# A fused attention and int8 FFN kernel: some waits and instructions of its loop in another order

## The chip, the cores and the metric

The kernel runs on one core of a Trainium2 chip. The metric is the device time of one execution in microseconds (us); several executions are timed, and their median is compared.

## The reference, cut to what matters

Four sequences of 512 tokens with 256 features. Attention has 32 heads of 64 over 8 key and value heads (4 query heads to each group), with rotary embedding and a causal mask; the FFN is one int8 product with a scale for each token.

```python
def attn(x, Wq, Wk, Wv, Wo):          # H, KVH, D = 32, 8, 64
    q, k = apply_rope(heads(x @ Wq), pos), apply_rope(heads(x @ Wk), pos)
    k, v = repeat(k, 4), repeat(heads(x @ Wv), 4)
    scores = where(causal, q @ k.T / sqrt(D), finfo.min)
    return (softmax(scores) @ v) @ Wo
def ffn(x, weight, w_scale, bias):
    scale = maximum(max(abs(x)), 1e-7) / 127
    q = int8(clip(round(x / scale), -128, 127))
    return float16(int32(q @ weight.T) * scale * w_scale + bias)
x = x + attn(layernorm(x), Wq, Wk, Wv, Wo)
x = x + ffn(layernorm(x), weight, w_scale, bias)
```

## The kernel before

The work is a loop of 32 passes, `s` = 0 to 31, one for each pair of a batch (`s // 8`) and a key and value head (`s % 8`). A pass treats 4 heads times 4 tiles of 128 queries. The query tiles are taken in the order 0, 3, 2, 1 (index `v`), and for each `v` the causal blocks of 128 keys, 10 blocks `t` in all. A preamble up to about 65 us normalises the tokens, makes the transposed input `xT` and all values, and the FFN of a batch runs inside the passes of the next one (the last batch's FFN is a tail behind the loop).

There is no planner. The order of every engine's instructions is written out by hand in one list for each engine, and engines meet only in semaphores. An engine that waits holds back everything that stands behind in its list.

Precision comes from splitting each operand in a high part and the rest, the low part. So the queries of pass `s`, two tiles `j` = 0 and 1 with two heads each, travel like this:

1. TensorE: `project(s, j)` (helper line 621), two passes ahead. ScalarE: `keep_raw(s, j)` (L956) takes it from PSUM into `raw[j]`; it waits until `keep_low` of the pass before has read that buffer.
2. SyncE: `swap_halves(s, j)` (L302), 4 DMAs. GpSimd: `rotate_first`, `rotate_second`, `rotate_sum` (L438, L444, L452).
3. ScalarE: `keep_high(s, j)` (L985) writes the high half, counted in `hi_kept`. GpSimd: `keep_low(s, j)` (L490) waits for that and writes the low half, counted in `lo_kept`.
4. SyncE: `place_queries(s, j)`, 4 DMAs of 128 KB into `qT`: 2 of the high half (L336), 2 of the low half (L340). Each adds 16 to `q_placed[j]`.
5. TensorE: `scores(s, 0)` (L717 to L719) waits for 64 on both `q_placed` (L714). It stands near the end of pass `s - 1`, behind `project(s + 1, 1)` and `turn_output(s - 1, 2)`, and ahead of the last two `attend`.

Keys go the same way, for two passes at once in even passes (`project_keys`, `keep_raw_keys`, `swap_key_halves`, the three `rotate_keys_...`, `keep_high_keys`, `keep_keys_low`, `place_keys`); in odd passes these functions return at once.

The scores of a pass are 11 groups `a` in three PSUM banks; group `a` waits until the exponentials of the group three before it are done (L708). VectorE takes the maxima (`maxima`, L1349), ScalarE the exponentials (`exponentials`, L1017, with a read of the accumulator behind each). `turn(s, t)` (L732) transposes four heads of a block and waits until all four exponentials of its `v` are done; groups 1 to 4 are the four heads of `v` = 1, group 5 to 8 those of `v` = 2. `keep_probT` (L1029, ScalarE) and `keep_probT_low` (L1338, VectorE) split the result, `attend` (L748) multiplies it by the values. `normalise_output`, `turn_output` (L796), `keep_oT` and `keep_oT_low`, `out_product` (L621) and `add_product` bring it through Wo into the residual.

Wo is loaded in 8 chunks of 256 rows. In odd passes up to 5, ScalarE's `keep_wo(c)` (L942) and GpSimd's `keep_wo_low(c)` (L496, waits for `wo_hi`) split chunks `s + 1` and `s + 2`. In GpSimd's list (L570 to L594) both stand behind `rotate_sum(s+1, 1)` and ahead of `keep_low(s + 1, 1)`.

The FFN of a finished batch, from pass 8 on, by `s % 8`: GpSimd's `done_rstd` at 1, `normalise_done` (L546) of two tiles each at 1 and 3, `scale_inputs` (L554) at 2 and 4, `add_bias` and `add_residual` at 5 and 7. At 3 to 6 one tile each goes through TensorE's `turn_quant` (L771), VectorE's `keep_quant` (L1428), TensorE's `ffn_product` (L785, waits for `qT_kept`) and VectorE's `scale_product`.

Of the kernel before, what the change touches and what calls it, by code (L numbers as in the profile page):

```python
# [49 lines left out]
def attention_ffn_kernel(nc: bass.Bass, x: bass.AP, w_group: bass.AP, w_value: bass.AP, w_out: bass.AP,  # L50
# [9 lines left out]
    with ctx:  # L60
# [137 lines left out]
        def tile_no(s, j):  # L198
            return s * QUERY_PAIRS + j
# [60 lines left out]
        def biased_tiles(s):  # L260
            return tiles_of(s, {5: (0, 1), 7: (2, 3)})
# [3 lines left out]
        def _(sp):  # L265
# [61 lines left out]
            def place_queries(s, j):  # L327
                if not inside(s):
                    return
                if s == 1:  # L330
                    sp.wait_ge(q_placed[1 - j], 64)
                    sp.wait_ge(q_placed[j], 64)
                q_hi, q_lo = query_parts(s, j)
                sp.wait_ge(hi_kept, tile_no(s, j) + 1)
                for a in range(2):
                    sp.dma_start(qT[s % 2][0:64, 2 * j + a, :].bitcast(f32),  # L336
                                 q_hi[64 * a:64 * a + 64, :].bitcast(f32)).then_inc(q_placed[j], 16)
                sp.wait_ge(lo_kept, tile_no(s, j) + 1)
                for a in range(2):
                    sp.dma_start(qT[s % 2][64:128, 2 * j + a, :].bitcast(f32),  # L340
                                 q_lo[64 * a:64 * a + 64, :].bitcast(f32)).then_inc(q_placed[j], 16)

            def store_tile(f):
                if f is None:
# [40 lines left out]
        def _(pool):  # L385
# [75 lines left out]
            def rotate_keys_second(s):  # L461
                m = key_pair_at(s)
                if m is None:
                    return
                pool.wait_ge(swapped[KEYS], m * 64 + 64)
                nc.gpsimd.tensor_tensor(swp[KEYS][:, :], swp[KEYS][:, :], sin[:, :], ALU.mult).then_inc(keys_second, 1)
# [103 lines left out]
            for s in range(STEPS):  # L570
                keep_low(s + 1, 0)
                rotate_first(s + 1, 1)
                rotate_second(s + 1, 1)
                rotate_sum(s + 1, 1)
                rotate_keys_first(s + 2)
                rotate_keys_second(s + 2)
                if s % 2 == 1:
                    keep_wo_low(s + 1)
                    keep_wo_low(s + 2)
                done_rstd(s)  # L580
                for f in biased_tiles(s):
                    add_bias(f)
                    add_residual(f)
                keep_low(s + 1, 1)
                rotate_keys_sum(s + 2)
                for f in normalised_tiles(s):
                    normalise_done(f)
                scale_inputs(scaled_tiles(s))
                keep_keys_low(s + 2)
                split_group_weights(s + 3)  # L590
                load_group_weights(s + 5)
                rotate_second(s + 2, 0)
                rotate_first(s + 2, 0)
                rotate_sum(s + 2, 0)  # L594
# [9 lines left out]
        def _(pe):  # L604
# [246 lines left out]
            for s in range(STEPS + 1):  # L851
                turn(s, 0)
                scores(s, 4)
                scores(s, 5)
                project_keys(s + 2)
                turn_output(s - 1, 3)
                scores(s, 6)
                turn(s, 1)
                attend(s, 0)
                turn(s, 2)  # L860
                out_product(s - 1, 3)
                turn_quant(done_tile(s))
                scores(s, 7)
                turn(s, 3)
                scores(s, 8)
                ffn_product(done_tile(s))
                scores(s, 9)
                turn_output(s, 0)
                turn(s, 4)
                project(s + 2, 0)  # L870
                scores(s, 10)
                turn(s, 5)
                attend(s, 1)
                attend(s, 2)
                attend(s, 3)
                attend(s, 4)
                turn(s, 6)
                out_product(s, 0)
                turn_output(s, 1)
                turn(s, 7)  # L880
                attend(s, 5)
                attend(s, 6)
                turn(s, 8)
                out_product(s, 1)
                attend(s, 7)
                turn(s, 9)
                project(s + 2, 1)
                turn_output(s, 2)
                scores(s + 1, 0)
                attend(s, 8)  # L890
                attend(s, 9)
                scores(s + 1, 1)
                scores(s + 1, 2)
                out_product(s, 2)
                scores(s + 1, 3)
# [9 lines left out]
        def _(act):  # L905
# [207 lines left out]
            for s in range(STEPS + 1):  # L1113
                if s == STEPS:
                    root(3, slice(LOOP_TILES, LAST_TILE))
                exponentials(s, 1, 0)
                exponentials(s, 1, 1)
                keep_probT(s, 0)
                exponentials(s, 1, 2)
                exponentials(s, 1, 3)  # L1120
                keep_high(s + 1, 0)
                keep_oT(s - 1, 3)
                keep_raw_keys(s + 2)
                if s % 2 == 1:
                    keep_wo(s + 1)
                keep_probT(s, 1)
                keep_probT(s, 2)
                exponentials(s, 2, 0)
                exponentials(s, 2, 1)
                if s % 2 == 1:  # L1130
                    keep_wo(s + 2)
                exponentials(s, 2, 2)
                keep_probT(s, 3)
                keep_probT(s, 4)
                exponentials(s, 2, 3)
                keep_raw(s + 2, 0)
                keep_oT(s, 0)
                exponentials(s, 3, 0)
                exponentials(s, 3, 1)
                keep_high(s + 1, 1)  # L1140
                keep_probT(s, 5)
                keep_probT(s, 6)
                exponentials(s, 3, 2)
                keep_oT(s, 1)
                exponentials(s, 3, 3)
                keep_probT(s, 7)
                keep_high_keys(s + 2)
                keep_probT(s, 8)
                round_tile(done_tile(s + 1))
                keep_probT(s, 9)  # L1150
                to_whole(done_tile(s + 1))
                if s == STEPS:
                    root(4, slice(LAST_TILE, TOK_TILES))
                keep_oT(s, 2)
                keep_raw(s + 2, 1)
                for h in range(GROUP_HEADS):
                    exponentials(s + 1, 0, h)
# [7 lines left out]
        def _(dve):  # L1165
# [286 lines left out]
            for s in range(STEPS + 1):  # L1452
# [18 lines left out]
                normalise_output(s, 0)  # L1471
                keep_probT_low(s, 2)
                batch_statistics(s, 0)
                keep_quant(done_tile(s))
                maxima(s, 7)
                maxima(s, 8)
                scale_product(done_tile(s))
                keep_probT_low(s, 3)
# [95 lines left out]
```

## Time and profile before

| | |
|---|---|
| time, 3 runs | 816.96 us median, 816.79 to 819.13 |
| profiled execution | 819.13 us, its span 817.3 us |
| mean granted TensorE clock | 0.984 of full |
| TensorE matmuls (PE) | 770.8 us busy, 94% of the span |
| TensorE weight loads (PEld) | 650.5 us, 80% |
| VectorE (DVE) | 630.8 us, 77% |
| ScalarE (ACT) | 628.8 us, 77% |
| GpSimd (POOL) | 572.7 us, 70% |

The span runs from the first to the last instruction of the profiled execution; its time is a little longer. Busy shares are averages over stages with different limits. Matmuls are pipelined and their ends are modelled, so a busy PE is not PE at its peak. In rows of instructions the first number is the start in us from the span's start, the second the time taken; instructions of one line that follow each other are merged (x4), and a bracket gives the idle time of the engine just before it and what ended it. SP is SyncE, its queue SPq.

### The profile page before, as it was taken

The page shows a single profiled execution, that of the slowest core. Times are in us where ns is not written, and L with a number is a line of the kernel's source. Part 1 is how long each engine was busy: PE and PEld are TensorE (multiplying, and loading weights), DVE is VectorE, ACT ScalarE, POOL GpSimd, SP SyncE. Part 2 cuts the span into 40 slices and gives each one's busy share as a digit, 9 for nine tenths or more (in the row PEclk, how much of TensorE's full clock was granted, in tenths as well). Part 3 has the DMA queues.
Part 4 walks back from the last instruction along what each step waited for, and adds up shares of the span by engine and source line. Part 5 has one row for each costly group of instructions (what it writes and reads, how often), then busy time and mean ns, then how long its engine had stood idle before and what let it go on. Part 6 is the DMA issues. An engine that isn't in the chain of part 4 may idle for free.

```text
span 817.3 us, 23731 instructions
## 1 busy us (share of the span) xinstructions
PE 770.8 (94%) x8390; PEld 650.5 (80%) x8390; DVE 630.8 (77%) x1392; ACT 628.8 (77%) x1733; POOL 572.7 (70%) x527
## 2 busy tenths in 40 slices
PE   4799999999999999999999999999999999999982
PEld 3578888888888888888888888888888888888761
DVE  5757877777778878887778887877778787778884
ACT  4478888787777888788778888788778877787762
POOL 4466868776767876877786886877886887775403
PEclk9899999999999999999999999999999999999995
DMA  7254545564554444554654454554644544454300
GB/s 254 58 123 97 127 114 134 127 144 101 128 124 105 114 113 103 127 118 99 142 124 103 107 122 101 126 121 99 142 119 98 114 112 107 92 109 101 79 1 26
DMA packets 56996, 91.02 MB, mean 111 GB/s; under 512 B 12592, under 2 KB 19248, under 8 KB 56880
## 3 DMA queue, kind: packets, MB, share of 16 engines
q1 hardware_dynamic: 53808, 79.02, 42.0%
q0 software_dynamic: 3072, 10.49, 4.8%
q8 instruction: 69, 1.13, 0.6%
q14 instruction: 47, 0.39, 0.2%
HBM read 16.06 MB, written 2.10 MB: 22 GB/s over the span
## 4 chain that ended last, share of the span: by engine, by line
PE 69%; DVE 10%; ACT 7%; issue 6%; DMA 5%; SPq 4%; ACTq 0%; DVEq 0%
PE x_bank L621 20%; PE t_bank L732 13%; PE o_bank L748 10%; PE s_bank L717 9%; PE s_bank L718 7%; DMA qT<-wv 4%; PE s_bank L719 3%; DVE probT L1338 3%; ACT prob L1017 3%; SPq L302 2%; PE t_bank L621 2%; PE ot_bank L796 2%; DVE o_norm L1373 1%; SPq L336 1%; DVE neg_max L1349 1%
## 5 line engine op out<-in xcount | busy, mean ns | idle before, releaser
L1017 ACT ACTIVATE prob<-s_bank,neg_max 128x384 f32<-128x384 f32 (+3 forms) x512 | 266.0, 530 | 65.2 <-DVE neg_max L1349 65.1
L1349 DVE TENSOR_REDUCE neg_max<-s_bank 128x1 f32<-128x384 f32 (+3 forms) x352 | 215.9, 636 | 62.3 <-PE s_bank L719 58.8
L1338 DVE SCALAR_TENSOR_TENSOR probT<-t_bank,probT 128x512 f16<-128x512 f32 x320 | 215.5, 682 | 29.2 <-ACT probT L1029 28.4
L1029 ACT ACTIVATE probT<-t_bank 128x512 f16<-128x512 f32 x320 | 189.2, 600 | 46.9 <-PE t_bank L732 40.9
L732 PE MATMUL t_bank<-ident,prob 128*128 128x128 f32 x1280 | 199.3, 278 | 4.8 <-DVE probT L1338 1.4
L717 PE MATMUL s_bank<-kT,qT 128*128 128x384 f32 (+3 forms) x512 | 193.6, 379 | 5.2 <-DMA qT<-wv 2.6
L490 POOL TENSOR_TENSOR wv<-raw,wv 128x512 fp32r<-128x512 f32 x62 | 79.5, 1282 | 134.7 <-ACT wv L985 134.7
L718 PE MATMUL s_bank<-kT,qT 128*128 128x384 f32 (+3 forms) x512 | 164.7, 322 | 0.0
L732 PEld LDWEIGHTS t_bank<-ident,prob 128*128 128x128 f32 x1280 | 136.4, 141 | 14.2 <-issue 7.2
L748 PE MATMUL o_bank<-value,probT 128*128 128x64 f16 x3840 | 138.4, 193 | 0.0
L748 PEld LDWEIGHTS o_bank<-value,probT 128*128 128x128 f16 x3840 | 130.0, 98 | 2.5
L621 PE MATMUL x_bank<-xT,wg 128*128 128x512 f32 x468 | 128.8, 411 | 1.0 <-DVE xT L1248 1.0
L621 PE MATMUL x_bank<-wo,oT 128*128 128x256 f32 x768 | 123.3, 296 | 1.5 <-DVE oT L1384 1.5
L719 PE MATMUL s_bank<-mask,ident_b 128*128 128x128 bf16 x512 | 118.0, 230 | 0.0
L717 PEld LDWEIGHTS s_bank<-kT,qT 128*128 128x128 f32 x512 | 99.7, 195 | 13.6 <-ACT prob L1017 6.9
L1017 ACT ACTIVATION_READ_ACCUMULATOR prob<-s_bank,neg_max 128x1 f32 x512 | 106.3, 208 | 0.0
L621 PEld LDWEIGHTS x_bank<-wo,oT 128*128 128x128 f32 x768 | 100.0, 191 | 5.0 <-DVE oT L1384 5.0
L718 PEld LDWEIGHTS s_bank<-kT,qT 128*128 128x128 f32 x512 | 97.8, 191 | 1.6
L719 PEld LDWEIGHTS s_bank<-mask,ident_b 128*128 128x128 bf16 x512 | 49.4, 96 | 60.9 <-issue 55.4
L621 PEld LDWEIGHTS x_bank<-xT,wg 128*128 128x128 f32 x468 | 83.1, 191 | 15.5 <-POOL wg L424 1.4
L452 POOL TENSOR_TENSOR raw<-raw,swp 128x512 f32<-128x512 f32 x64 | 82.0, 1282 | 10.0 <-DVE raw L1264 3.1
L444 POOL TENSOR_TENSOR swp<-swp,sin 128x512 f32<-128x512 f32 x64 | 82.4, 1288 | 8.5 <-DMA swp<-raw 7.8
(121 smaller groups left out, 980.8 us busy)
## 6 DMA issues: line engine op xcount, KB each, us to landing
qT<-wv SPq DMA_DIRECT2D x248, 128.0 KB, 2.4
swp<-raw SPq DMA_DIRECT2D x320, 64.0 KB, 2.1
kT<-key_pair SPq DMA_DIRECT2D x128, 128.0 KB, 2.4
wg_raw<-in_w_group POOLq DMA_DIRECT2D x16, 384.0 KB, 4.6
wg_raw<-in_w_group POOLq DMA_DIRECT2D x16, 256.0 KB, 4.1
resid<-in_x SPq DMA_DIRECT2D x4, 512.0 KB, 9.0
out<-resid SPq DMA_DIRECT2D x16, 128.0 KB, 2.2
wo_stage<-in_w_out SPq DMA_DIRECT2D x4, 256.0 KB, 2.9
```

Source lines behind the costliest of these rows:

```text
L444: nc.gpsimd.tensor_tensor(swp[j][:, :], swp[j][:, :], sin[:, :], ALU.mult).then_inc(rope_second, 1)
L452: nc.gpsimd.tensor_tensor(raw[j][:, :], raw[j][:, :], swp[j][:, :], ALU.add).then_inc(rope_done, 1)
L621: last = nc.tensor.matmul(out_ap, left(a, k), right(b, k), start=(k == 0 and (a, b) == (HI, HI)), stop=(k == n - 1 and (a, b) == (LO, HI)))
L717: nc.tensor.matmul(bank, q, kT[s % 2][:, HI, 0:n], start=True, stop=False)
L718: nc.tensor.matmul(bank, q, kT[s % 2][:, LO, 0:n], start=False, stop=False)
L719: last = nc.tensor.matmul(bank[:, i * P:n], ident_b[:, :], mask[:, :], start=False, stop=True)
L732: last = nc.tensor.transpose(t_bank[B % TURN_BANKS][:, h * P:(h + 1) * P], prob[:, B % PROBS, h, :], ident[:, :])
L748: last = nc.tensor.matmul(o_bank[:, h * HEAD_DIM:(h + 1) * HEAD_DIM], probT[B % TURNED][:, a, h, :], value[:, c, b * Q_TILES + k, g * HEAD ...
L1017: nc.scalar.activation(prob[:, slot:slot + blocks, h, :], s_bank[G % SCORE_BANKS][:, at * n:(at + 1) * n].rearrange("p (k n) -> p k n", n= ...
L1029: nc.scalar.activation(turned_half[B % TURNED][HI], t_bank[B % TURN_BANKS][:, :], ACT.Copy, scale=PROB_SCALE).then_inc(probT_hi, 1)
L1338: nc.vector.scalar_tensor_tensor(out=turned_half[B % TURNED][LO], in0=t_bank[B % TURN_BANKS][:, :], scalar=PROB_SCALE, in1=turned_half[B % ...
L1349: nc.vector.tensor_reduce(neg_max[:, s % 2, u:u + len(heads)], s_bank[G % SCORE_BANKS][:, 0:len(heads) * n].rearrange("p (h n) -> p h n", ...
```

## The change

Nothing is computed otherwise; only the order of instructions and waits differs.

- SyncE, `place_queries`: it waits for `lo_kept` at its start and no longer for `hi_kept`, and issues its four DMAs as high, low, high, low.
- GpSimd: the keys' sum, `normalise_done` and `scale_inputs` stand ahead of `keep_low(s + 1, 1)`, the normalisations also ahead of `add_bias` and `add_residual` (they never fall into one pass).
- TensorE and VectorE: `scores(s, 7)` stands ahead of `turn_quant`, and `maxima(s, 7)` ahead of `keep_quant`.
- ScalarE: `keep_high(s + 1, 0)` stands ahead of `exponentials(s, 1, 3)`; in odd passes `keep_wo(s + 2)` stands behind `keep_high_keys`, and no longer between the exponentials of `v` = 2.

```diff
             def place_queries(s, j):
                 if not inside(s):
                     return
+                sp.wait_ge(lo_kept, tile_no(s, j) + 1)
                 if s == 1:
                     sp.wait_ge(q_placed[1 - j], 64)
                     sp.wait_ge(q_placed[j], 64)
                 q_hi, q_lo = query_parts(s, j)
-                sp.wait_ge(hi_kept, tile_no(s, j) + 1)
                 for a in range(2):
-                    sp.dma_start(qT[s % 2][0:64, 2 * j + a, :].bitcast(f32),
-                                 q_hi[64 * a:64 * a + 64, :].bitcast(f32)).then_inc(q_placed[j], 16)
-                sp.wait_ge(lo_kept, tile_no(s, j) + 1)
-                for a in range(2):
-                    sp.dma_start(qT[s % 2][64:128, 2 * j + a, :].bitcast(f32),
-                                 q_lo[64 * a:64 * a + 64, :].bitcast(f32)).then_inc(q_placed[j], 16)
+                    h = 2 * j + a
+                    rows = slice(64 * a, 64 * a + 64)
+                    sp.dma_start(qT[s % 2][0:64, h, :].bitcast(f32), q_hi[rows, :].bitcast(f32)).then_inc(q_placed[j], 16)
+                    sp.dma_start(qT[s % 2][64:128, h, :].bitcast(f32), q_lo[rows, :].bitcast(f32)).then_inc(q_placed[j], 16)
...
                 rotate_keys_first(s + 2)
                 rotate_keys_second(s + 2)
+                rotate_keys_sum(s + 2)
                 if s % 2 == 1:
                     keep_wo_low(s + 1)
                     keep_wo_low(s + 2)
                 done_rstd(s)
+                for f in normalised_tiles(s):
+                    normalise_done(f)
                 for f in biased_tiles(s):
                     add_bias(f)
                     add_residual(f)
+                scale_inputs(scaled_tiles(s))
                 keep_low(s + 1, 1)
-                rotate_keys_sum(s + 2)
-                for f in normalised_tiles(s):
-                    normalise_done(f)
-                scale_inputs(scaled_tiles(s))
                 keep_keys_low(s + 2)
...
                 out_product(s - 1, 3)
+                scores(s, 7)
                 turn_quant(done_tile(s))
-                scores(s, 7)
                 turn(s, 3)
...
                 exponentials(s, 1, 2)
+                keep_high(s + 1, 0)
                 exponentials(s, 1, 3)
-                keep_high(s + 1, 0)
                 keep_oT(s - 1, 3)
...
                 exponentials(s, 2, 1)
-                if s % 2 == 1:
-                    keep_wo(s + 2)
                 exponentials(s, 2, 2)
...
                 keep_probT(s, 7)
                 keep_high_keys(s + 2)
+                if s % 2 == 1:
+                    keep_wo(s + 2)
                 keep_probT(s, 8)
...
                 batch_statistics(s, 0)
+                maxima(s, 7)
                 keep_quant(done_tile(s))
-                maxima(s, 7)
                 maxima(s, 8)
```

## Rows read from the trace of the kernel before

**Rows 1.** The chain that ended last: shares of the span by engine.

```profile
PE 69%; DVE 10%; ACT 7%; issue 6%; DMA 5%; SPq 4%; ACTq 0%; DVEq 0%
```

**Rows 2.** Sum over 31 stretches, first scores of pass to pass: us, busy times.

```profile
sum 715.79, PE 703.81 PEld 598.79 DVE 565.37 ACT 576.17 POOL 537.92; mean PE 22.70 PEld 19.32 DVE 18.24 ACT 18.59 POOL 17.35
```

**Rows 3.** Instructions in order of time, TensorE, pass 5: the next pass's first scores.

```profile
193.88 0.30 PE L717 MATMUL s_bank<-kT,qT 128*128 128x128 f32 x1 [0.37 <-DMA qT<-wv]
```

**Rows 4.** The same view, SyncE's queue, pass 5: `place_queries(6, 1)`.

```profile
187.78 1.23 SPq L336 DMA_DIRECT2D qT<-wv  x2
189.05 1.25 SPq L340 DMA_DIRECT2D qT<-wv  x2
```

**Rows 5.** The instructions of line 340 over the whole run: issue to landing.

```profile
DMA to landing us min/median/max: 2.2/2.4/4.1
```

**Rows 6.** In order of time, ScalarE, pass 5: `keep_wo(7)`, `keep_high(6, 1)`, `keep_probT(5, 7)`.

```profile
181.39 0.66 ACT L942 ACTIVATE wo<-ffn_rows 128x512 fp32r<-128x512 f32 x1
...
186.41 0.64 ACT L985 ACTIVATE wv<-raw 128x512 fp32r<-128x512 f32 x1
...
190.39 0.60 ACT L1029 ACTIVATE probT<-t_bank 128x512 f16<-128x512 f32 x1 [0.38 <-PE t_bank L732]
```

**Rows 7.** In order of time, GpSimd, pass 5: `keep_wo_low(7)`, `keep_low(6, 1)`.

```profile
184.97 1.28 POOL L496 TENSOR_TENSOR wo<-ffn_rows,wo 128x512 fp32r<-128x512 f32 x1
187.13 1.29 POOL L490 TENSOR_TENSOR wv<-raw,wv 128x512 fp32r<-128x512 f32 x1 [0.88 <-ACT wv L985]
```

**Rows 8.** Two stretches of the preamble: us, busy times, granted clock, DMA share, GB/s.

```profile
22.90:29.76 6.86, 5.03 (x44) 3.64 (x43) 4.41 (x14) 4.14 (x9) 4.61 (x5) 0.74 0.22 50
29.76:36.58 6.82, 6.82 (x27) 5.50 (x28) 4.71 (x19) 1.85 (x4) 1.90 (x2) 0.76 0.36 77
```

**Rows 9.** In order of time, TensorE, preamble: six matmuls of 512 columns, twice.

```profile
29.94 2.91 PE L621 MATMUL t_bank<-wv,xT 128*128 128x512 f32 x6
...
44.07 1.63 PE L621 MATMUL t_bank<-wv,xT 128*128 128x512 f32 x6
```

**Rows 10.** Who waited for whom: us in total, times, longest.

```profile
POOL wv L490 <- ACT wv L985: 134.7, 59, 7.1
```

**Rows 11.** In order of time, GpSimd, pass 9: `keep_low(10, 1)`, two `normalise_done`.

```profile
279.80 1.28 POOL L490 TENSOR_TENSOR wv<-raw,wv 128x512 fp32r<-128x512 f32 x1
281.08 2.44 POOL L546 TENSOR_SCALAR value<-resid,mean_var,rstd 128x256 f32<-128x256 f32 x2
```

**Rows 12.** In order of time, TensorE, pass 9: the next pass's first scores.

```profile
285.81 0.30 PE L717 MATMUL s_bank<-kT,qT 128*128 128x128 f32 x1 [0.23 <-DMA qT<-wv]
```

**Rows 13.** In order of time, SyncE's queue, pass 15: `place_queries(16, 1)`, high halves.

```profile
418.95 1.23 SPq L336 DMA_DIRECT2D qT<-wv  x2
```

**Rows 14.** In order of time, GpSimd, pass 15: `keep_low(16, 1)`.

```profile
418.29 1.29 POOL L490 TENSOR_TENSOR wv<-raw,wv 128x512 fp32r<-128x512 f32 x1 [0.41 <-ACT wv L985]
```

**Rows 15.** In order of time, VectorE, pass 12: `keep_quant`, then maxima 7 and 8.

```profile
343.09 0.28 DVE L1428 TENSOR_SCALAR value<-ot_bank 128x256 bf16<-128x256 bf16 x1
343.29 1.01 DVE L1349 TENSOR_REDUCE neg_max<-s_bank 128x1 f32<-128x384 f32 x2
```

**Rows 16.** In order of time, TensorE, pass 12: `ffn_product`.

```profile
343.43 0.39 PE L785 MATMUL x_bank<-fwT,value 128*128 128x256 bf16 x2 [0.18 <-DVE value L1428]
```

**Rows 17.** In order of time, ScalarE, pass 1: `exponentials(1, 1, 3)`, `keep_high(2, 0)`.

```profile
86.48 0.69 ACT L1017 ACTIVATE prob<-s_bank,neg_max 128x512 f32<-128x512 f32 x1
...
87.16 0.62 ACT L985 ACTIVATE wv<-raw 128x512 fp32r<-128x512 f32 x1
```

**Rows 18.** In order of time, TensorE, pass 1: `turn(1, 1)`, `turn(1, 2)`, `out_product(0, 3)`.

```profile
87.32 0.66 PE L732 MATMUL t_bank<-ident,prob 128*128 128x128 f32 x4
...
88.16 0.63 PE L732 MATMUL t_bank<-ident,prob 128*128 128x128 f32 x4
88.72 0.98 PE L621 MATMUL x_bank<-wo,oT 128*128 128x256 f32 x6
```

**Rows 19.** In order of time, TensorE, pass 6: `turn(6, 1)`.

```profile
201.86 0.61 PE L732 MATMUL t_bank<-ident,prob 128*128 128x128 f32 x4
```

## The prediction, made before the changed kernel was run

> **What bounds the kernel now.** I read three kinds of view: the chain that ended last, the busy times by stage, and the order in time of each engine around one pass of the loop. The chain gives TensorE 69% of the span; the rest is VectorE 10%, ScalarE 7%, DMAs 5%, SyncE's queue 4% [rows 1]. Cut at the first scores of each pass, the 31 stretches from 55.5 to 771.3 us add up to 715.79 us, with TensorE busy in 703.81: 12.0 us are idle in all [rows 2]. So nothing off TensorE can win much, but whatever makes TensorE wait is paid in full. It nearly does already at one point: `scores(s+1, 0)` waits for the queries of the next pass. In pass 5 it starts at 193.88 after a wait that a DMA ended [rows 3]. The reader is to follow that DMA back: SyncE issued the high halves from 187.78 and the low halves from 189.05 (two each, about 0.62 us apiece) [rows 4], and a placement lands a median 2.4 us after its issue, 4.1 at worst [rows 5]; in pass 5 the last was issued at 189.68 and took 4.0. Before that, ScalarE made the high half (`keep_high`, 186.41 to 187.05) [rows 6] and GpSimd the low half (`keep_low`, 187.13 to 188.42) [rows 7]. I took the same times in all 31 passes. A landing is followed by the scores within some 0.13 us where they had waited; the slack above that is 0.0 to 0.4 us in 23 passes, and 1.2 at most. So a later `keep_low(s+1, 1)` stops TensorE almost one for one.
>
> **keep_wo(s+2), passes 1, 3 and 5** (later, no chunk is left). It leaves ScalarE's queue at 181.39 and comes behind `keep_probT(s, 7)`, which starts at 190.39; `keep_high_keys` has nothing to do in odd passes [rows 6]. GpSimd's `keep_wo_low(s+2)`, now at 184.97, waits for it, and stands in GpSimd's queue ahead of `keep_low(s+1, 1)` [rows 7]. Behind that stand the split and load of weights and the next rotations; only `keep_low` has someone who waits at once. The new chain in pass 5: 190.39 + 0.52 (ScalarE's start to start behind such a copy) + 0.66 (`keep_wo`) = 191.57; + 0.07 + 1.25 (`keep_wo_low`, start to start) + 1.28 = 194.17 for the end of `keep_low`, not 188.42; four issues from 194.22, the last at 196.1; + 2.4 = 198.5; + 0.13 = 198.65. Against 193.88 that is 4.8 us. The same length of chain, 8.26 us from `keep_probT(s, 7)`, gives 5.1 in pass 1 and 5.4 in pass 3, 15.2 together. Those placements landed in 2.6, 2.3 and 4.0 us so far, a mean of 3.0, so I add 0.6 to each: **17.0 us**, and 12 to 20 as ends. On ScalarE the moved copy falls into a gap before `keep_probT(s, 8)`, and where it leaves, ScalarE then waited for a maximum anyway, so nothing comes back.
>
> **What the stops do to TensorE's clock.** The granted clock is 1.00 in all 31 stretches. In the preamble it was 0.74 on average in a stretch in which TensorE idled for 1.83 us of 6.86, and 0.76 in the next [rows 8], so half speed (1.2 instead of 2.4 GHz) held for about 3.6 + 3.3 = 6.8 us, falling some 2.7 us after TensorE fell idle. Six matmuls of 512 columns took 2.91 us in it, 1.63 at full clock [rows 9]. Each stop here is over 5 us of unbroken idleness; if the clock falls 2.7 us into it, 3.0 us of the slow time lie in the stop and 3.8 on work, which loses 3.8 x (1 - 1.63/2.91) = 1.7 us. Three times: **5.1 us**, 0 to 9. The Trainium skill, "TensorE: Matmul & The Clock Gate", section "HAM oscillation — how this bites in real kernels", tells that a wait for data between bursts of matmuls sends the array back to half rate, each time anew. By that rule this term stands; by the 31 stretches at 1.00 alone, with their 12.0 us of short stops, it would be nothing, and the sum 5.1 lower.
>
> **normalise_done ahead of keep_low, passes 9, 17 and 25.** GpSimd waits for ScalarE ahead of a `keep_low` 59 times for 134.7 us, but there are 62 of them in the loop [rows 10]: the three without a wait are the second ones of these passes, where `done_rstd` fills GpSimd up to 279.80 (pass 9), and the two normalisations come behind in 2.44 us [rows 11]. Moved ahead they delay it by 2.44, less 0.68 for the earlier start of GpSimd's chain (below): + 1.76. In pass 9 `keep_low` ends at 282.84; + 0.05 + 1.9 + 2.4 + 0.13 = 287.3, against 285.81 now [rows 12]. The three passes give 1.5, 2.0 and 1.7; their placements took 3.8, 3.2 and 3.7 us so far, so here too I take 3.0 instead of 2.4: **7.0 us**, 4 to 10. In passes 11, 19 and 27 GpSimd idled 4.0 us ahead of `keep_low`, which covers the same 2.44. The keys' sum (1.28 us, even passes) fits into 1.4 to 2.1 us of idle time plus the 0.68, except in pass 6, where 0.18 + 0.68 leave 0.4 to pay. `scale_inputs` is 0.23 us into idle time.
>
> **All four placements behind lo_kept.** For tile 0 SyncE comes late in even passes (keys first) and has time in odd ones: nothing. For tile 1 it matters where SyncE is there before `keep_low` ends. In pass 15 the first issue was at 418.95 [rows 13], `keep_low` ended at 419.58 [rows 14]: 0.68 later for all that follows. Over the passes not counted yet, and less each one's slack, I get 0.8, 0.7, 0.3, 0.7, 0.7, 0.3, 0.4, 0.6, 0.7, 0.7 and 0.15 (passes 6, 7, 8, 14, 15, 16, 18, 24, 26, 27, 30), and 0 in the others, where SyncE came from its swaps after `keep_low`: **6.0 us**, 2 to 9. Behind the waiting SyncE stand the placing of keys and swaps that are wanted a pass later.
>
> **turn_quant and keep_quant later**, 12 passes (3 to 6 of each batch from pass 8). VectorE runs `keep_quant` at 343.09 right behind a subtraction, then two maxima in 1.01 us, so 0.47 between starts [rows 15]; `ffn_product` at 343.43 has waited 0.18 us for `keep_quant` [rows 16]. One maximum ahead of it makes that wait 0.47 longer, and all of TensorE's queue with it. The earlier maximum only helps an exponential that TensorE doesn't await. 12 x 0.47 = **5.6 us**, 0 to 6.
>
> **keep_high(s+1, 0) ahead of the last exponential of v = 1.** In pass 1 that exponential starts at 86.48 and `keep_high` at 87.16 [rows 17], so `keep_high` starts 0.68 earlier and the exponential ends 0.52 later. `turn(s, 1)` follows it at once, 87.32; between `turn(s, 2)` at 88.16 and `out_product` at 88.72 stand 0.56 us where 0.39 would do [rows 18]. So 0.52 - 0.17 = 0.35 us are lost in each of 15 odd passes: **5.3 us**, 0 to 8. In even passes `project_keys` covers it: in pass 6 the turn starts at 201.86 [rows 19], 0.86 behind the exponential's end. None of the last three parts can gain more than its share of the 12.0 us of idle time; a gain of theirs is rival (d).
>
> **Sum:** 17.0 + 5.1 + 7.0 + 6.0 + 5.6 + 5.3 = 46.0 us. The profiled execution took 819.13 us (span 817.3), so 865.1 by its own time. It was the slowest of three; the median is 816.96, and 816.96 + 46.0 = **863 us**. No term overlaps with another: each stands at another place of TensorE's queue, and `keep_high(s+1, 1)` hangs on `project`, so it shifts with TensorE.
>
> **Rivals.** (a) *The clock stays up.* The waits are as above without the 5.1: 858. For it: no stretch of the loop has left 1.00; against it: the preamble. (b) *Only GpSimd's queue counts.* The small terms (6.0, 5.6, 5.3) drown in slack of other engines, as a matmul's end is modelled: 817 + 17.0 + 5.1 + 7.0 = 846. Against it: the stretches hold only 12.0 us of idle time. (c) *Slow landings and slow clock everywhere.* All stops of passes 1, 3, 5, 9, 17, 25 land in 4.0 us (+6) and the clock falls in the last three too (+9): 878. (d) *Faster*: the earlier `keep_high` lets GpSimd finish its chain 0.68 us sooner and the queries land sooner. That pays only where GpSimd, and not ScalarE's `keep_high(s+1, 1)`, decides when the second `keep_low` starts, and no longer than TensorE's 12.0 us of idle time last: at best 805. Against it: GpSimd idled ahead of that `keep_low` in 28 of 31 passes, and in the other three the normalisations go ahead. (e) *The edits do nothing*: if the copy of Wo were waited for by nobody, 817; the order of GpSimd's queue speaks against it.
>
> **How the numbers follow.** Forecast 0.50, (a) 0.20, (b) 0.14, (c) 0.12, (d) 0.02, (e) 0.02. The forecast's own range is 853 to 871. From 842 to 880 it takes in (a), (b) and most of (c), with the ends of the terms. A measurement of this kernel can tell 0.3%, 2.5 us, from no change; (d) gives faster 0.02, (e) same 0.02, the rest slower 0.96.
>
> **What would show it.** Right: in passes 1, 3 and 5 GpSimd waits some 6 us for ScalarE's copy of Wo, TensorE idles 5 to 6 us ahead of the pass's next scores, and the granted clock leaves 1.00 behind it; in passes 9, 17 and 25 TensorE idles about 2 us there; `ffn_product` waits 0.65 us, not 0.18; `turn(s, 1)` waits half a microsecond in odd passes. Wrong, and with it the size: no wait of GpSimd for Wo, or scores that start with the queries long landed.

## The result: 856.1 us against 816.9, and where the 39 us went

The changed kernel takes 856.14 us (median of 4 runs, 850.78 to 858.17), the kernel before 816.88 (median of 4, 814.78 to 819.13): a ratio of 1.047, 95% interval 1.041 to 1.053. A ratio is worked out from all runs and not from the two medians, here and below, so it can differ from their quotient by 0.1 to 0.2%. Forecast were 863, with 842 to 880 as the range. The direction, the places and the size of the whole came out. Single terms did not: four were some 30 to 80% too large, and one cost, that of the keys' sum, had been put at almost nothing.

The profiled execution took 853.25 us. The chain that ended last has changed hands in part: GpSimd, absent from the first view's list before [rows 1], holds 13% of it.

```profile
span 851.4 us, 23731 instructions
...
PE 53%; POOL 13%; issue 9%; DMA 8%; DVE 7%; SPq 5%; ACT 5%; ACTq 0%; POOLq 0%; DVEq 0%
```

The waits of the changed kernel (engine and line, who was waited for, us in total, times, longest) name the parts one by one:

```profile
PE s_bank L715 <- DMA qT<-wv: 23.0, 16, 4.0
PE t_bank L730 <- ACT prob L1015: 9.2, 18, 0.6
PE x_bank L783 <- DVE value L1426: 8.5, 12, 0.7
...
POOL wo L494 <- ACT wo L940: 19.6, 3, 6.6
POOL raw L457 <- DMA swp<-raw: 15.9, 14, 1.9
```

The same rows of the kernel before:

```profile
POOL raw L459 <- DMA swp<-raw: 3.1, 4, 1.2
...
PE s_bank L717 <- DMA qT<-wv: 2.6, 7, 1.0
...
PE x_bank L785 <- DVE value L1428: 2.1, 12, 0.2
...
PE t_bank L732 <- ACT prob L1017: 1.2, 2, 0.6
```

The first row of the changed kernel is TensorE at `scores(s+1, 0)`, waiting for queries: 23.0 us, where it had been 2.6 in 7 passes. The second is `turn` waiting for an exponential, 9.2 instead of 1.2. The third is `ffn_product` waiting for `keep_quant`, 8.5 instead of 2.1. The last two are GpSimd's: the three waits for ScalarE's copy of Wo, of 6.6 us at most, are new; the waits for the swapped keys had been 3.1 us in 4 passes.

Cut at the first scores of each pass like [rows 2], the 31 stretches sum up to

```profile
sum 753.53, PE 708.46 PEld 603.84 DVE 569.69 ACT 576.05 POOL 538.45; mean PE 22.85 PEld 19.48 DVE 18.38 ACT 18.58 POOL 17.37
```

which is 37.7 us more than 715.79; 33.1 of them are idle time of TensorE (45.1 against 12.0). The other 4.7 are busy time: 7.2 more in passes 2, 4, 6 and 26, which ran in part at a lower clock, and 2.5 less in all the others together. (Outside these stretches the profiled run was 3.6 us shorter than the one of before, 3.2 of it in the preamble, which takes 51.9 to 55.5 us in the twelve profiles whatever the edits.) Where no query lands late a pass repeats to within some hundredths of a us, so the lengths of single passes tell more than the time of a run. In us:

| pass | before | changed | what differs there |
|---|---|---|---|
| 1, 3, 5 | 22.69, 22.38, 22.99 | 26.75, 26.71, 26.77 | stop for Wo's low half |
| 2, 4, 6 | 22.83, 22.86, 23.24 | 25.39, 24.42, 25.44 | clock after the stop |
| 9, 17, 25 | 22.77, 22.29, 22.56 | 24.21, 24.18, 24.68 | normalisations ahead of `keep_low` |
| 26 | 23.32 | 25.99 | clock again, keys' sum, placements |
| 11, 13, 19, 21, 29 | 22.97 to 22.99 | 23.62 to 23.64 | `keep_quant`, `keep_high` |
| 12, 20, 22, 28 | 23.52 to 23.54 | 23.99 to 24.06 | `keep_quant` |
| 7, 8, 10, 14 to 16, 18, 24, 27, 30 | 21.92 to 23.98 | 22.65 to 24.52 | placements, keys' sum, in part `keep_quant` and `keep_high`; 6.9 us together |
| 0 | 24.62 | 24.63 | nothing |
| 23 | 23.56 | 22.52 | a late landing (a stop of 1.02 us) in the profile of before and not in this one (last section) |

**The stop in pass 5**, engine by engine (instructions in order of time; ScalarE, then GpSimd, then SyncE, then TensorE):

```profile
198.90 0.61 ACT L1027 ACTIVATE probT<-t_bank 128x512 f16<-128x512 f32 x1
199.38 0.65 ACT L940 ACTIVATE wo<-ffn_rows 128x512 fp32r<-128x512 f32 x1
199.90 0.62 ACT L1027 ACTIVATE probT<-t_bank 128x512 f16<-128x512 f32 x1
...
200.11 1.28 POOL L494 TENSOR_TENSOR wo<-ffn_rows,wo 128x512 fp32r<-128x512 f32 x1 [6.56 <-ACT wo L940]
201.34 1.30 POOL L488 TENSOR_TENSOR wv<-raw,wv 128x512 fp32r<-128x512 f32 x1
...
204.49 0.60 SPq L339 DMA_DIRECT2D qT<-wv  x1
...
207.00 0.30 PE L715 MATMUL s_bank<-kT,qT 128*128 128x128 f32 x1 [3.99 <-DMA qT<-wv]
```

GpSimd waits 6.56 us for the copy, makes its low half, and only then the low half of the queries, which ends at 202.64. The last placement is issued at 204.49, and TensorE has idled 3.99 us. From `keep_probT(5, 7)` at 198.90 to the scores it is 8.10 us; the forecast had 8.26 for the same chain. In [rows 6] and [rows 7] the same instructions stood at their old places.

**The clock.** Stretches around the first stop (us, busy times, granted clock, DMA share, GB/s):

```profile
101.00:102.00 1.00, 0.00 (x0) 0.00 (x0) 0.00 (x0) 0.00 (x0) 1.00 (x1) 1.00 0.95 209
102.00:103.00 1.00, 0.00 (x0) 0.00 (x0) 0.00 (x0) 0.00 (x0) 0.70 (x2) 0.68 0.98 205
103.00:104.00 1.00, 0.29 (x2) 0.32 (x2) 0.00 (x0) 0.00 (x0) 0.98 (x2) 0.50 0.91 199
...
109.00:110.00 1.00, 1.00 (x8) 0.71 (x7) 0.78 (x2) 0.62 (x2) 0.00 (x0) 0.91 0.05 18
```

It falls to 1.2 GHz at 102.4, inside the stop, and is back at 109.2: 6.8 us at half speed, as in the preamble [rows 8]. Most of it lies on the work of pass 2, whose TensorE is busy for 25.36 us, not 22.81. Behind the stops of passes 3 and 5 it went otherwise: the clock fell only 1.2 us after TensorE was working again (157.0 and 208.2, the stops had ended at 155.8 and 207.0) and was low for 3.4 us, all of it work. TensorE was busy 1.6 us longer in each of passes 4 and 6.

### The profile page after: what moved, and what is told of

Its sections match the earlier page's. It is cut to its first block, busy times and chain, and to the rows that moved or that the text cites. A ratio compares the mean times of both kernels' runs of the same rounds, so it can differ in the third digit from the quotient of the medians.

```text
span 851.4 us, 23731 instructions
## 1 busy us (share of the span) xinstructions
PE 771.7 (91%) x8390; PEld 652.4 (77%) x8390; DVE 635.0 (75%) x1392; ACT 628.7 (74%) x1733; POOL 573.3 (67%) x527
## 4 chain that ended last, share of the span: by engine, by line
PE 53%; POOL 13%; issue 9%; DMA 8%; DVE 7%; SPq 5%; ACT 5%; ACTq 0%; POOLq 0%; DVEq 0%
PE x_bank L619 15%; PE t_bank L730 9%; PE o_bank L746 8%; PE s_bank L715 8%; PE s_bank L716 6%; DMA qT<-wv 5%; POOL wv L488 4%; PE s_bank L717 3%; SPq L338 3%; ACT prob L1015 2%; DMA swp<-raw 2%; PE t_bank L619 2%; PE ot_bank L794 2%; SPq L312 1%; POOL raw L450 1%
## 5 line engine op out<-in xcount | busy, mean ns | idle before, releaser
L715 PE MATMUL s_bank<-kT,qT 128*128 128x384 f32 (+3 forms) x512 | 195.7, 384 | 25.3 <-DMA qT<-wv 23.0
L716 PE MATMUL s_bank<-kT,qT 128*128 128x384 f32 (+3 forms) x512 | 166.8, 326 | 0.0
L730 PEld LDWEIGHTS t_bank<-ident,prob 128*128 128x128 f32 x1280 | 136.4, 141 | 20.7 <-ACT prob L1015 13.6
L746 PE MATMUL o_bank<-value,probT 128*128 128x64 f16 x3840 | 141.0, 194 | 0.0
L746 PEld LDWEIGHTS o_bank<-value,probT 128*128 128x128 f16 x3840 | 132.5, 99 | 2.3
L715 PEld LDWEIGHTS s_bank<-kT,qT 128*128 128x128 f32 x512 | 101.3, 198 | 35.1 <-issue 26.6
L716 PEld LDWEIGHTS s_bank<-kT,qT 128*128 128x128 f32 x512 | 99.6, 194 | 1.6
```

Of the source, the lines that this page charges most:

```text
L715: nc.tensor.matmul(bank, q, kT[s % 2][:, HI, 0:n], start=True, stop=False)
L716: nc.tensor.matmul(bank, q, kT[s % 2][:, LO, 0:n], start=False, stop=False)
L730: last = nc.tensor.transpose(t_bank[B % TURN_BANKS][:, h * P:(h + 1) * P], prob[:, B % PROBS, h, :], ident[:, :])
L746: last = nc.tensor.matmul(o_bank[:, h * HEAD_DIM:(h + 1) * HEAD_DIM], probT[B % TURNED][:, a, h, :], value[:, c, b * Q_TILES + k, g * HEAD ...
```

## The experiments

All kernels are the one before with some of the parts, unless said otherwise. Each is compared with runs of the kernel before made beside it, so "before" differs by up to 2 us between experiments, and the ratios are what can be compared. Theory 1: each part pays at its own place. The rivals differ and stand with each expectation.

**1. place_queries alone** (the SyncE part of the diff).

> The kernel before with the change to place_queries alone (all four placements behind lo_kept, high and low in turn). Theory 1, every edit pays at its own place and the parts add: the placement of tile 1 starts up to 0.7 us later in the passes in which SyncE used to be there ahead of keep_low, less the slack of each; the prediction's sum was 6.0 us, the trace of the changed kernel suggests less, 3 to 5: 820 to 823, and scores(s+1, 0) waits for a DMA in more passes than 7. Theory 2, the parts need each other: alone it costs nothing (within 1.5 us of before), since the high halves were hidden anyway.

Measured 820.18 us, before 813.46: ratio 1.0073 (1.0048 to 1.0098). The passes say where: 6, 7, 8, 9, 14 to 18 and 24 to 27 are longer by 0.2 to 0.9 us (without pass 23, 6.4 in all), the others equal to 0.06, but for passes 1 and 5, 0.3 and 0.2 shorter. Waits of the scores for a placement:

```profile
PE s_bank L715 <- DMA qT<-wv: 7.3, 13, 1.1
```

13 times, 7 before. Theory 1, and nearly the forecast's 6.0; but 2.2 of it lie in passes 9, 17 and 25, which the forecast counted elsewhere, so the eleven passes of its list had 4.7.

**2. GpSimd's order alone** (keys' sum, `normalise_done`, `scale_inputs`).

> The kernel before with GpSimd's order alone changed (keys' sum, normalise_done, scale_inputs ahead of the second keep_low). Theory 1: passes 9, 17 and 25 grow by 0.9 to 1.4 us each, 3.4 in all (less than with the later placements, since the high halves are issued early), and the keys' sum costs 0.5 in all, as the idle time of 1.4 to 2.1 us ahead of keep_low covers it: 821. Theory 2, the keys' sum costs by itself in all even passes, whatever ScalarE does: 0.7 us in each of 15, together 10 more: 831.

Measured 818.96, before 813.46: 1.0048 (1.0022 to 1.0074). Passes 9, 17 and 25 take 23.64, 23.65 and 23.63 us, longer by 0.9, 1.4 and 1.1, as expected; of the even passes only 24 grew (0.5), the rest stayed within 0.06 or got shorter. So the keys' sum alone costs TensorE next to nothing, and the rival falls. But it isn't covered by idle time of GpSimd, as the expectation had it. In the kernel before `keep_low` ends 1.36 us behind `keep_high` in every even pass; here it ends 0.3 to 1.3 us later than that in passes 6, 10, 16, 18, 24 and 26, 3.8 us in all. Pass 26 (ScalarE's `keep_high`, then GpSimd's keys' sum, `scale_inputs` and `keep_low`):

```profile
672.30 0.65 ACT L985 ACTIVATE wv<-raw 128x512 fp32r<-128x512 f32 x1
...
672.79 1.28 POOL L474 TENSOR_TENSOR raw<-raw,swp 128x512 f32<-128x512 f32 x1
674.16 0.23 POOL L554 TENSOR_SCALAR in_scale<-in_scale 128x2 f32<-128x2 f32 x1
674.37 1.27 POOL L490 TENSOR_TENSOR wv<-raw,wv 128x512 fp32r<-128x512 f32 x1
```

`keep_low` ends 2.68 us behind `keep_high`, 1.3 late, and TensorE waits 0.04 us: the high halves were issued 1.9 and 1.3 us before that end, and only two placements are left behind `lo_kept`, not four.

**3. scores(s, 7) and maxima(s, 7) ahead, alone.**

```diff
-                turn_quant(done_tile(s))
                 scores(s, 7)
+                turn_quant(done_tile(s))
...
-                keep_quant(done_tile(s))
                 maxima(s, 7)
+                keep_quant(done_tile(s))
```

> The kernel before with scores(s, 7) ahead of turn_quant and maxima(s, 7) ahead of keep_quant alone. Theory 1: ffn_product waits 0.5 us longer in each of 12 passes, the passes grow by as much and nothing gives it back: 822 to 823. Theory 2, it is taken from slack elsewhere: 817 to 818, with the longer wait in the trace all the same.

Measured 821.55, before 813.46: 1.0084 (1.0058 to 1.0110). The 12 passes are longer by 0.39 to 0.57 us, 5.6 in all. The rows of the changed kernel in pass 12 show the same (VectorE, then TensorE, in order of time), beside [rows 15] and [rows 16]:

```profile
361.59 0.68 DVE L1336 SCALAR_TENSOR_TENSOR probT<-t_bank,probT 128x512 f16<-128x512 f32 x1
362.19 0.55 DVE L1347 TENSOR_REDUCE neg_max<-s_bank 128x1 f32<-128x384 f32 x1
362.65 0.28 DVE L1426 TENSOR_SCALAR value<-ot_bank 128x256 bf16<-128x256 bf16 x1
...
362.99 0.39 PE L783 MATMUL x_bank<-fwT,value 128*128 128x256 bf16 x2 [0.71 <-DVE value L1426]
```

One maximum of 0.46 us from start to start stands between, and TensorE's wait went from 0.18 to 0.71. Nothing gave it back. (By the ratio the kernel is 6.8 us slower, with 4.7 to 8.9 as the interval; the 5.6 lie inside it.)

**4. keep_high(s + 1, 0) ahead, alone.**

```diff
+                keep_high(s + 1, 0)
                 exponentials(s, 1, 3)
-                keep_high(s + 1, 0)
```

> The kernel before with keep_high(s + 1, 0) ahead of exponentials(s, 1, 3) alone. Theory 1: turn(s, 1) starts 0.52 us later in the odd passes, of which 0.17 to 0.35 are left behind out_product: 15 passes, 2.6 to 5.3 us, 820 to 822; even passes keep their length. Theory 2, the earlier start of GpSimd's chain lets queries land sooner and pays for it: 815 to 817.

Measured 818.73, before 813.46: 1.0053 (1.0039 to 1.0068). Odd passes 11, 13, 19, 21 and 29 are longer by 0.17 to 0.22 us, most even ones equal; 7, 17, 18, 26 and 27 by 0.4 to 0.9, where a placement landed late. TensorE's waits in it:

```profile
PE t_bank L732 <- ACT prob L1017: 9.2, 18, 0.6
...
PE s_bank L717 <- DMA qT<-wv: 2.1, 6, 0.7
```

The wait for the exponential is the 9.2 us of the full change; the kernel as a whole is slower, and where a pass came out shorter (pass 14 by 0.2 us) it is as short in experiment 5, in which `keep_high` stays. So rival (d) of the forecast falls. Theory 1, by the quiet odd passes at its lower end, 0.2 us each; by the ratio 4.3 us in all.

**5. keep_wo alone** (the last part of the diff on ScalarE).

> The kernel before with keep_wo(s + 2) moved behind keep_high_keys alone (passes 1, 3 and 5). Theory 1, GpSimd's queue: keep_low waits behind keep_wo_low, which waits for ScalarE; passes 1, 3 and 5 grow by 3 to 4 us each (with the low halves placed right behind keep_low, about 0.6 less than with all four behind it), and the granted clock drops behind each stop, 1.5 to 2.6 us more in passes 2, 4 and 6: 14 to 18 us in all, the other passes as before. Theory 2, it is the placing of all four behind lo_kept that makes the stop: then under 5 us in all.

Measured 829.00, before 815.43: 1.0144 (1.0098 to 1.0190). Passes 0 to 5 (stretch, us, busy times, granted clock, DMA share, GB/s; busy times in the order of [rows 8]):

```profile
51.90:76.65 24.75, 24.08 (x234) 19.90 (x232) 18.00 (x35) 20.14 (x53) 16.61 (x14) 1.00 0.36 80
76.65:101.94 25.29, 22.38 (x254) 18.84 (x253) 17.68 (x37) 19.38 (x54) 17.23 (x14) 1.00 0.50 118
101.94:126.35 24.41, 24.39 (x258) 20.80 (x259) 17.94 (x37) 17.89 (x50) 17.42 (x16) 0.93 0.49 112
126.35:151.60 25.25, 22.39 (x255) 18.87 (x254) 17.69 (x37) 19.38 (x54) 17.34 (x14) 0.99 0.50 118
151.60:177.44 25.84, 25.81 (x259) 22.22 (x259) 17.95 (x37) 17.88 (x50) 17.48 (x16) 0.88 0.46 106
177.44:202.74 25.30, 22.39 (x256) 18.86 (x254) 17.69 (x37) 19.38 (x54) 17.38 (x14) 0.99 0.50 119
```

Passes 1, 3 and 5 grew by 2.6, 2.9 and 2.3 us, TensorE idle, less than the 3 to 4 expected; passes 2, 4 and 6 by 1.6, 3.0 and 3.1, TensorE busy at a lower clock. Together 15.4 us over three copies of 0.65 us, in this one execution. By the ratio it is 11.7, and one execution took 823.18 at a mean clock of 0.983, the others 828.92 to 831.59 at 0.975 to 0.979: what the clock costs differs from one execution to the next. The rival (placing behind `lo_kept` makes the stop) falls, yet it has a share: alone the stop is 2.7 us at most, in the full change 4.0, because with the old order only two placements, not four, are left when the low half is ready (1.25 us of issuing less; the high halves had been issued 3.9 to 5.4 us before).

**6. All but keep_wo** (the changed kernel with the copy put back).

> The changed kernel with keep_wo(s + 2) back where it was: all other parts of the change. Theory 1 (queue and clock): the time falls by what passes 1 to 6 had gained, 18 us less about 1 for the other parts there, so 22 to 25 us above the kernel before remain; granted clock 1.00 in passes 1 to 6. Theory 2, the stops come from the sum of small delays: then passes 1, 3 and 5 keep over 1 us each.

Measured 836.10, before 815.43: 1.0259 (1.0218 to 1.0300). That is 20.7 us, a little under what was expected. Passes 1, 3 and 5 take 22.52, 22.56 and 23.09 us at a clock of 1.00, so 12.1 us of the full change are the three stops. Passes 2, 4 and 6 take 4.8 less. TensorE's longest wait for queries is now 1.6 us, not 4.0:

```profile
PE s_bank L715 <- DMA qT<-wv: 11.8, 12, 1.6
```

The four ratios of experiments 1 to 4 add up to 1.0258, but each is only known to 0.15 to 0.26%, so that they add is shown to some 4 us and no better. The passes, with pass 23 left out, give 17.7 us for the four together and 21.6 for this kernel: 3.9 us come only when the parts meet.

**7. The same, keys' sum back behind the second keep_low.**

```diff
-                rotate_keys_sum(s + 2)
...
                 keep_low(s + 1, 1)
+                rotate_keys_sum(s + 2)
```

> As the last one, and the keys' sum back behind the second keep_low. Theory 1: with keep_high ahead, GpSimd's rotations of the keys wait for the DMAs that swap their halves, so the head start is lost and the keys' sum stands between keep_high and keep_low; without it, GpSimd idles again ahead of the second keep_low in the even passes 6, 8, 10, 16, 18, 24 and 26, keep_low ends 1.37 us behind keep_high's end, and these passes get 0.1 to 0.5 us shorter each, 2 us in all. Theory 2, the keys' sum is covered and only the placement costs: no change, within 0.5 us by the passes.

Measured 834.74, before 815.43: 1.0232 (1.0198 to 1.0266). The two ratios overlap, so times alone don't settle it. The passes say more: 6, 8, 16, 18, 24 and 26 are shorter by 1.4, 0.3, 1.0, 0.4, 1.2 and 1.8 us, 6.1 together. Of pass 26, 1.6 is clock, which fell in one run and not in the other, behind stops of 1.63 and 1.67 us in pass 25, where the keys' sum has no part; so some 4.5 us are left, with landings in them. Pass 10, on the list, isn't shorter, and pass 23 had a late landing of 1.4 us in this run, so as a time the size is rough. What no landing touches is the end of `keep_low`: behind the end of `keep_high` it comes after 1.36 us in every even pass here, and 0.1 to 1.2 us later than that in the seven listed passes of experiment 6, 4.7 us in all. That the keys' sum delays the low half is shown. In GpSimd's waits `keep_low` waited for ScalarE 51 times with the keys' sum ahead, and 59 times again, as in [rows 10], without it:

```profile
POOL wv L488 <- ACT wv L983: 126.8, 51, 6.7
```

```profile
POOL wv L488 <- ACT wv L983: 139.1, 59, 6.4
```

The first is experiment 6, the second this one. Pass 10 of the changed kernel shows why (GpSimd, in order of time; `keep_high(11, 1)` on ScalarE ended at 320.67):

```profile
314.81 1.28 POOL L450 TENSOR_TENSOR raw<-raw,swp 128x512 f32<-128x512 f32 x1
317.34 1.29 POOL L457 TENSOR_TENSOR raw<-raw,cos 128x512 f32<-128x512 f32 x1 [1.25 <-DMA swp<-raw]
318.59 1.28 POOL L464 TENSOR_TENSOR swp<-swp,sin 128x512 f32<-128x512 f32 x1
319.94 1.27 POOL L472 TENSOR_TENSOR raw<-raw,swp 128x512 f32<-128x512 f32 x1
321.31 0.23 POOL L552 TENSOR_SCALAR in_scale<-in_scale 128x2 f32<-128x2 f32 x1
321.52 1.26 POOL L488 TENSOR_TENSOR wv<-raw,wv 128x512 fp32r<-128x512 f32 x1
```

The rotation of the keys waits 1.25 us for their swapped halves, whose DMAs no edit had made earlier. The head start of 0.68 us from `keep_high` ends there, and the keys' sum, with the 0.23 us of `scale_inputs` behind it, reaches past the moment at which `keep_low` could start: it starts 0.85 us behind the end of `keep_high`, some 0.75 late. But in experiment 2, without the head start, `keep_low` was late by nearly as much (3.8 us) and hardly a pass grew. What differs between the two is that here all four placements wait for the low half. So the cost looks like one of the keys' sum and `place_queries` together; no run has these two alone.

**8. The changed kernel with keep_wo_low(s + 2) behind keep_low(s + 1, 1).**

```diff
                     keep_wo_low(s + 1)
-                    keep_wo_low(s + 2)
...
                 keep_low(s + 1, 1)
+                if s % 2 == 1:
+                    keep_wo_low(s + 2)
```

> The changed kernel with GpSimd's keep_wo_low(s + 2) behind keep_low(s + 1, 1) instead of ahead of it; ScalarE's keep_wo stays late. Theory 1, the price is that of the queue's order: the stops of passes 1, 3 and 5 vanish and so does the slow clock, and the time is that of the kernel with keep_wo put back, within 1 us. Theory 2, the late copy itself disturbs ScalarE's order: passes 1, 3 and 5 stay 0.6 us (one copy) or more above it.

Measured 836.73, before 815.43: 1.0257 (1.0228 to 1.0286), the ratio of experiment 6. The copy on ScalarE is as late as in the full change; passes 1 and 3 take 22.75 and 22.52 us at full clock. Pass 5 took 23.92, 0.8 over experiment 6: its last placement was issued 0.3 us later behind `keep_low` and landed in 4.0 us, not 3.4. The price of `keep_wo` was GpSimd's queue, not ScalarE's.

**9. keep_quant one instruction earlier than before** (ahead of `keep_probT_low(s, 2)`), an attempt at a better kernel.

> The kernel before with VectorE's keep_quant one instruction earlier (ahead of keep_probT_low(s, 2)) instead of one later. If the wait of ffn_product is set by the place of keep_quant in VectorE's list, as the change's part there showed by its cost of 0.46 us a pass, the wait of 0.18 us goes in all 12 passes: 2.2 us less, ratio 0.997. The rival: the later keep_probT_low delays a turn or an attend by its 0.2 us and nothing is won.

Measured 813.85, before 815.50: ratio 0.9983 (0.9967 to 0.9999). `ffn_product` no longer waits inside the loop, but passes 13, 21 and 29 are only 0.08 to 0.11 us shorter, half of the 0.18: some of it came back. It is the only kernel here with a ratio below 1, and by under the 0.3% that the forecast set as the limit, so a gain is likely and not more.

**10. The same, and the second keep_high ahead of two exponentials.**

> As the last one, and ScalarE's keep_high(s + 1, 1) ahead of exponentials(s, 3, 0) and (s, 3, 1), so that the second keep_low ends up to 0.9 us earlier. If queries that land just in time are what stops TensorE at scores(s+1, 0), the waits for a placement (2.6 us in 7 passes before) shrink to those where SyncE itself is late: 1 to 2 us less than the last kernel. The rival: SyncE's four swaps end only then, so the placements start no earlier and nothing changes.

Measured 817.16, before 815.50: 1.0010 (0.9987 to 1.0032). Nothing was won. In its profile the placement waits were 4.8 us in 6 passes, of which one alone 2.6: in pass 7 a DMA took 2.1 us to issue and landed 6.3 us after its start, and pass 8 then ran at a mean clock of 0.87. A change that wins some tenths in a pass drowns in such events.

## Why the prediction was right or wrong, point by point

- **What bounds the kernel**: held. Idle time of TensorE was the measure of nearly everything; each part but the keys' sum showed as a longer wait of TensorE at the place named. The stops of passes 1, 3 and 5 were 4 us, not the 5 to 6 named as the sign, those of passes 9, 17 and 25 1.4 to 1.9, not 2.
- **keep_wo, 17.0 us forecast, 12.1 measured** (passes 1, 3 and 5 of the full change against experiment 6). The chain of 8.26 us was right (8.10). Its starting point was not: the step "`keep_probT(s, 7)`, which starts at 190.39" read the wrong row. Four such copies stand in that stretch of pass 5; 190.39 is `keep_probT(5, 8)`, and the seventh starts a row earlier, in pass 5 of the kernel before at 189.39:

```profile
189.39 0.61 ACT L1029 ACTIVATE probT<-t_bank 128x512 f16<-128x512 f32 x1
```

That is 1.0 us in each of three passes. The 0.6 us added for slow landings didn't come either: those placements landed in 2.3 to 2.4 us. 17.0 - 3.0 - 1.8 = 12.2.
- **The clock, 5.1 forecast**: 4.8 in passes 2, 4 and 6 (full change against experiment 6), 7.6 in experiment 5. The fall 2.7 us into the stop and the length of 6.8 us were met in pass 1. In passes 3 and 5 neither was: the clock fell 5.1 and 5.2 us after TensorE fell idle, with TensorE working again, and for 3.4 us. In the three together TensorE's busy time rose by 5.7. So that the sum of 5.1 is so close is in part luck; experiment 5, with shorter stops, lost more. By the rule of the Trainium skill, "TensorE: Matmul & The Clock Gate", section "HAM oscillation — how this bites in real kernels", a wait for data between bursts of matmuls sends the array back to half rate each time; the trace agrees in all six stops of passes 1, 3 and 5 in the two kernels, with 1.6 to 3.1 us lost behind each, and not behind most of the shorter stops (last section). Rival (a), the clock stays up, is out. It also fell where the forecast had kept it up: after pass 25's stop of 1.92 us (pass 26: clock 0.93, TensorE busy 1.5 us longer). That piece of rival (c) came true.
- **normalise_done, 7.0 forecast**: 3.3 alone, and in the full change 5.5 in passes 9, 17 and 25 with every other part in it. The mechanism was right. Pass 9 of the changed kernel (ScalarE, then GpSimd):

```profile
295.49 0.64 ACT L983 ACTIVATE wv<-raw 128x512 fp32r<-128x512 f32 x1
...
296.00 2.44 POOL L544 TENSOR_SCALAR value<-resid,mean_var,rstd 128x256 f32<-128x256 f32 x2
298.42 1.28 POOL L488 TENSOR_TENSOR wv<-raw,wv 128x512 fp32r<-128x512 f32 x1
```

`keep_low` ends at 299.70, 3.57 us behind `keep_high` (296.13); the forecast had 282.84 - 279.13 = 3.71. What was too large is again the landing, 2.3 us and not 3.0, three times, 2.1 us; in pass 25 one DMA was issued 0.5 us late, which works the other way.
- **place_queries, 6.0 forecast**: 4.7 in the eleven passes listed, of which pass 6 was put at 0.8 with the keys' sum in it.
- **keep_quant, 5.6 forecast**: 5.6 by the passes of experiment 3, and the wait of `ffn_product` 0.71 where 0.65 was named.
- **keep_high, 5.3 forecast**: 0.2 us in a quiet odd pass, about 3.0 in 15, not 0.35. In pass 1 of experiment 4 the exponential ended 0.42 us later in the pass, not 0.52 (`keep_high` started 0.1 sooner than the exponential it displaced had), and 0.17 of it went into the gap as said.
- **The keys' sum, 0.4 forecast**: wrong in its reason. "Fits into 1.4 to 2.1 us of idle time plus the 0.68" took the head start of `keep_high` as one for the whole of GpSimd's chain. The rows of pass 10 show that the chain stands still at the keys' DMAs, and experiment 7 puts some 4.5 us on six passes, landings in it. The idle time was misread too: pass 6 isn't the only exception, it was 0.61 us in pass 24 and 0.87 in pass 16 of the kernel before:

```profile
441.97 1.29 POOL L490 TENSOR_TENSOR wv<-raw,wv 128x512 fp32r<-128x512 f32 x1 [0.87 <-ACT wv L985]
```

Alone the same part made `keep_low` late but hardly any pass longer (experiment 2), and the forecast had said that no term overlaps with another.
- **Rivals**: (b), that small terms drown, is out by experiments 1 to 4, each clear of 1. (d) is out by experiment 4, (e) by experiment 5. The number alone would not have told the forecast from (a): 856.1 is nearer to its 858 than to 863, and only the rows of the clock rule (a) out.

So the total was 7 us too high: the misread row (3.0), the landings (1.8 + 2.1), `keep_high` (2.3) and the placements (1.3) on one side, and on the other the keys' sum (4.5) and the clock of pass 26 (1.5), which were missing from it. Errors both ways partly cancel in the sum. The ledger doesn't close: added up, the measured terms give 41.7 us, the passes of the full change without pass 23 only 38.8. The terms come from profiles of different kernels, in which landings move single passes by up to 1 us, and the rest stays open.

## What to carry to other kernels

In hand-ordered queues, ask of every moved producer which engine waits for it in order, and what stands behind that wait: three copies of 0.65 us on an engine with room cost 17 us here, since another engine's queue had an urgent instruction behind them, and moving that one instruction ahead of the wait took all of it back. A stop of the matmul engine must be priced with the clock behind it. Idle time ahead of an instruction is cover only for work whose own inputs are there; before a head start is counted, look for the next DMA in the chain. And a delay that is free with one order of waits (the keys' sum in experiment 2) can be paid in full when more work is hung behind it.

## What the runs showed of the hardware

Short stops decide nothing by their length alone. Behind stops of 1.92 us (full change, pass 25), 1.63 (experiment 6, pass 25) and 1.37 (experiment 8, pass 9) the next pass ran at a mean clock of 0.93; behind 1.67 (experiment 7, pass 25), 1.44 and 1.42 (full change, passes 9 and 17), and behind the same 1.37 in experiment 7 (passes 9 and 17) it stayed at 1.00. In the eleven low stretches inside the loops of all kernels the clock fell 2.2 to 5.2 us after TensorE had fallen idle, in seven of them with TensorE already at work again. These low stretches had two lengths, 6.8 us (102.4 to 109.2) and 3.4 us (157.0 to 160.4), and I can't tell from these runs what decides between them.

Placements of 128 KB mostly land in 2.3 to 2.4 us, and now and then in 3.0 to 6.3. The slow ones aren't spread at random. In the twelve traces 378 of 2976 took 3.0 us or more, and in 375 of these a packet of 16 KB of the instruction queue was on its way between issue and landing; of the 2598 faster ones, that was so in 440. In the kernel before such a packet takes 0.9 to 1.6 us. Pass 23 there, from the issue of its last placement (606.2, landed in 3.8 us) to the scores, has one (packets, MB, share of the 16 DMA engines):

```profile
q8 instruction: 1, 0.02, 1.5%
```

It goes with this that the forecast's landings of 3.0 us didn't come. In passes 9 and 17 of the kernel before the packet fell among the placements, and they took up to 3.9 and 3.2 us; in the changed kernel it came before them, and they took 2.4 at most. The two go together in nearly every case; that the packet is the cause is not shown, as no run moves it. In pass 23 a late landing made the pass of two kernels over 1 us longer than the 22.3 to 22.5 us of the ten others. A single profile is good to about that much in a pass, and differences are to be read over many passes.
